# Attention's first value products issued later in a group, with ten probability buffers in place of eight

### What does this kernel compute?

```python
# x (4, 512, 128), 16 heads of 8 channels
attn = jnp.where(band, q @ k.T * scale, -inf)          # |i - j| <= 128
local_out = softmax(attn) @ v
topk_out = softmax(q @ k_t.T * scale) @ v_t            # 128 keys picked per head
global_out = softmax(q @ k_g.T * scale) @ v_g          # the first 64 keys
out = (local_out + topk_out + global_out) / 3.0
return out @ Wo.T + bo
...
x = x + _L0_attn_a_ref(_layernorm(x), ...)
x = x + _L0_ffn_ref(_layernorm(x), ...)
x = x + _L0_attn_b_ref(_layernorm(x), ...)
x = x + _L0_ffn_ref(_layernorm(x), ...)
```

### What does the change do?

Row 0's value products are issued at unit 7 in place of 5, and row 1's at unit 10 in place of 9. The products of rows 2, 3 and 4 stay at units 13, 17 and 21, those of row 5 at unit 1 of the next group. The ring of probability buffers has ten in place of eight; a unit's exponential thus waits for the value products of the unit ten before it, and not eight before it.

```diff
@@ -53,7 +53,8 @@
-PT_RING = 8
+PT_RING = 10
+PV_AT = {7: 0, 10: 1, 13: 2, 17: 3, 21: 4}
@@ -2080,9 +2081,9 @@
                     p2(g, r, n)
                     for v in scored_beside(g, u):
                         p1(*divmod(v, UNITS_Q))
-                    if n == 1 and r:
-                        pv(g, r - 1)
-                    elif n == 1 and g:
+                    if u in PV_AT:
+                        pv(g, PV_AT[u])
+                    elif u == 1 and g:
                         pv(g - 1, T + 1)
                     if u == qk_at(g) and g + 2 < NG:
                         transpose_qk(g + 2)
```

### What did one profiled run look like?

One profiled execution on the slowest core, in us unless ns is written; L12 is line 12 of the kernel. 1 busy time (PEld: TensorE's weight loads), 2 busy tenths in 40 slices (PEclk: granted clock), 3 DMA queues, 4 the chain that ended last, 5 costly groups with the idle time before them and its releaser, 6 DMA issues.

```text
span 568.8 us, 13123 instructions
## 1 busy us (share of the span) xinstructions
PE 490.3 (86%) x4267; PEld 305.5 (54%) x4267; DVE 389.4 (68%) x1400; ACT 354.9 (62%) x835; POOL 311.7 (55%) x464
## 2 busy tenths in 40 slices
PE   7999899877768888988789999989989696889886
PEld 3577667666434344445445544544555242658764
DVE  4876795459795698798878797776887570235225
ACT  7577665776118666667666687567656456557653
POOL 3411264556599975483099878598063442345440
PEclk9999999998988999999999999999999799999999
DMA  7997012754300000000000000001000104555506
GB/s 222 364 359 230 7 43 97 250 193 127 89 2 16 5 12 13 14 4 13 12 6 14 13 13 6 28 18 34 10 10 17 38 24 138 173 184 181 181 15 184
DMA packets 47539, 47.78 MB, mean 84 GB/s; under 512 B 10323, under 2 KB 39129, under 8 KB 47472
## 3 DMA queue, kind: packets, MB, share of 16 engines
q1 hardware_dynamic: 44464, 41.37, 23.0%
q0 software_dynamic: 3008, 5.58, 3.1%
HBM read 11.32 MB, written 19.48 MB: 54 GB/s over the span
## 4 chain that ended last, share of the span: by engine, by line
PE 63%; DVE 15%; issue 10%; ACT 8%; DMA 2%; POOL 1%; another core or an unknown queue 0%; SPq 0%; DVEq 0%; ACTq 0%; POOLq 0%
PE BANK L1825 6%; PE BANK L1924 6%; PE BANK L1793 5%; PE BANK L2011 4%; PE BANK L1901 4%; PE BANK L1781 4%; PE BANK L1873 3%; PE BANK L1927 3%; PE BANK L1930 3%; DVE QST L1454 2%; PE BANK L1730 2%; PE BANK L1878 2%; PE BANK L1896 2%; PE BANK L2149 2%; PE BANK L1808 2%
## 5 line engine op out<-in xcount | busy, mean ns | idle before, releaser
L1106 ACT ACTIVATE PT<-BANK 128x256 f32<-128x256 f32 (+2 forms) x352 | 162.3, 488 | 103.8 <-PE BANK L1901 75.9
L714 POOL TENSOR_SCALAR OH<-IOTA,POS 128x128 bf16<-128x128 bf16 x240 | 140.6, 618 | 5.7 <-DVE OH L1569 4.5
L1449 DVE CUSTOM_DVE_ANT_0 XN_a<-BANK,BANDQ 128x256 f32<-128x256 f32 (+1 forms) x128 | 62.4, 487 | 33.5 <-PE BANK L1873 26.6
L1449 DVE CUSTOM_DVE_ANT_0 XN_c<-BANK,BANDQ 128x384 f32<-128x384 f32 (+1 forms) x128 | 62.4, 488 | 17.8 <-PE BANK L1873 13.1
L722 POOL TENSOR_TENSOR SUM<-NRM 128x128 f32<-128x128 f32 x16 | 7.3, 459 | 107.2 <-DVE NRM L1470 107.2
L1924 PE MATMUL BANK<-PT,V 128*32 128x256 f32 (+1 forms) x512 | 48.4, 449 | 8.9 <-ACT OS L1115 8.3
L1454 DVE TENSOR_REDUCE QST<-BANK 128x4 f16<-128x512 f32 x64 | 42.4, 691 | 11.1 <-PE BANK L1878 10.8
L746 POOL DMA_INDIRECT yt_late<-QKV,IDY_late x31 | 30.3, 978 | 32.2 <-DVE QKV L1327 25.4
L1825 PE MATMUL BANK<-XNT_ALL,W 128*128 128x512 f32 x96 | 45.3, 596 | 0.0
L923 ACT ACTIVATE PT<-BANK 128x512 f32<-128x512 f32 x48 | 27.6, 598 | 20.7 <-PE BANK L1825 18.5
L1896 PE MATMUL BANK<-BANDK,IDB 128*128 128x256 bf16 x128 | 35.3, 276 | 5.2 <-issue 2.8
(11 more groups left out here) (363 smaller groups left out, 1290.6 us busy)
## 6 DMA issues: line engine op xcount, KB each, us to landing
xs_late<-W SPq DMA_DIRECT2D x1, 6984.0 KB, 37.9
xs_early<-W SPq DMA_DIRECT2D x1, 4680.0 KB, 18.0
KZB<-W SPq DMA_DIRECT2D x16, 256.0 KB
KZC<-W SPq DMA_DIRECT2D x15, 256.0 KB
PT<-W SPq DMA_DIRECT2D x11, 256.0 KB
QKV<-xs_late SPq DMA_DIRECT2D x31, 72.0 KB
W<-w SPq DMA_DIRECT2D x2, 1024.0 KB, 8.6
QKV<-xs_early SPq DMA_DIRECT2D x23, 72.0 KB
```

Of the source, the lines that this page charges most:

```text
L714: last = nc.gpsimd.tensor_scalar(OH[g % 2][:, i, t, :], IOTA[:, :], POS[:, t, c:c + 1], None, ALU.is_equal)
L1106: nc.scalar.activation(PT[u % PT_RING][:, 0:w], P2_BANK[u % SCORE_RING][:, 0:w], ACT.Exp, scale=SCALE).then_inc(S["exp_done"], 1)
L1449: nc.vector.tensor_tensor_reduce(out=JUNK[v % 2][:, 0:n], in0=P1_BANK[v % SCORE_RING][:, 0:n], in1=BANDQ[:, off:off + n], scale=1.0, scala ...
```

### How fast was the old version?

| | before |
|---|---|
| time, median of 3 | 573.74 us |
| time of the profiled execution | 570.56 us |
| span of the profiled execution | 568.8 us |
| PE busy | 490.3 us (86%) |
| DVE busy | 389.4 us (68%) |
| ACT busy | 354.9 us (62%) |
| POOL busy | 311.7 us (55%) |
| chain that ended last | PE 63%, DVE 15%, issue 10%, ACT 8% |

### What was predicted before the run?

No engine saturated; PE nearest its limit, losing short waits in its fixed order. Gains of 0.2 to 0.3 us in 15 groups, 3 to 4.5 us, less about 1 for DVE: likeliest 3 us, giving 570.7 us, between 567.0 and 575.0.

### Faster or slower?

Change in run time: +0.41%.

The change made the kernel slower, by a little: 575.04 us (median of 42 runs, 571.63 to 578.25) against 572.51 us before (median of 42 runs beside them, 567.85 to 575.83), a ratio of 1.0041 with a 95% interval of 1.0028 to 1.0055. The prediction was 570.7 us with a chance of 0.50 on faster; 575.04 lies just outside its range of 567.0 to 575.0. Each ratio in this document is estimated from the runs together with its interval; it differs a little from the quotient of the two medians (1.0044 here), which lies inside the interval in every case. One run in all, of the changed kernel with its stores issued later, fell into a slower state (595.60 us at a lower granted clock) and is left out of its times.

What follows compares the result with a forecast made beforehand.

Steps and rivals of the forecast that it cites:

- The wait for the output copy, 8.3 us in 13 places, is filled.: At unit 5, PE's first value product waits for ACT's output copy; two units of scores go ahead and fill the gap.
- 13.3 us of waits for exponentials: Over the run, value products on PE were said to wait 13.3 us more for exponentials.
- That is worth 3 to 4.5 us, less 1 for DVE.: Attention loop: 0.2 to 0.3 us gained in 15 groups, about 1 us lost to waits for DVE's maxima.
- the one foreseen: Unit 7's scores need unit 4's exponential, which ends about 0.25 us after the old wait's end; PE waits some 0.5 us.
- the 3 us forecast: Whole kernel: the likeliest gain, 3 us, with 0.50 chance of being faster by over 0.5%.
- nearly all of the 0.64 us comes back: Groups where unit 6 carries more work: nearly all of PE's 0.64 us idle before the first value product is regained.
- The second row's move is worth little.: Row 1's move puts one unit ahead of a product that waits for an exponential anyway: worth little.
- The two buffers only loosen a wait that ACT hardly has.: Probability ring: two added buffers loosen a wait ACT hardly has, as its idle ends on PE's scores.
- The way to the other side: Later products crowd between units 7 and 13, ACT's scores come 0.3 us later per group: 577 us; slower, chance 0.10.

### Why was the prediction wrong?

**The main cause.** The change is slower because one of the products that it moves shifts eight indirect stores of POOL against PE's order, and such stores hold up the semaphores of other engines. With row 1's value products moved from unit 9 to unit 10 in group 13 alone, and nothing else, the kernel took 1.0062 of its time before (interval 1.0029 to 1.0094). With the whole new order except that one move it took 0.9994 (0.9964 to 1.0023). The full change took 1.0041. In the traces, the three intervals from the output copy of group 12 to that of group 15 take 55.2 to 57.0 us with group 13's row 1 at unit 9 and 60.3 to 60.6 with it at unit 10, whatever the order elsewhere. With the stores of groups 13 and 14 issued behind the loop they take 44.8 us in the old order and 45.0 in the new one. That is 3.3 to 5.4 us lost against 1.0 us won in the groups ahead, and the measured time rose by 2.5 us.

**How the move does it.** In groups 9, 10, 13 and 14 POOL issues indirect DMA stores of rows for the experts, eight of them in group 13. At unit 9 PE also transposes the group before's output for the norm, behind row 1's products. With these at unit 10 the transposes go ahead of them. POOL follows the norm: its first store of group 13 begins 4.28 us after the transposes before and 4.25 after. But PE's matmuls that gather keys and values, at unit 13, now start 3.89 us after the transposes and not 3.03. So the distance from the gathering to the first store shrinks from 1.25 us to 0.36, and the stores begin before the gathering has ended.

| kernel | gathering starts, us | first store, us | distance | PE idle in group 13, us | copy of group 12 to 13, us | 12 to 15, us |
|---|---|---|---|---|---|---|
| before | 436.82 | 438.07 | 1.25 | 4.0 | 23.92 | 55.2 |
| ten buffers, old order | 438.58 | 439.84 | 1.26 | 4.6 | 24.82 | 57.0 |
| new order, old in row 1 of group 13 | 437.92 | 439.17 | 1.25 | 4.0 | 23.94 | 57.0 |
| after | 437.85 | 438.21 | 0.36 | 3.6 and 2.2 | 27.15 | 60.3 |
| new order, eight buffers | 441.09 | 441.46 | 0.37 | 3.8 and 2.2 | 25.73 | 60.6 |
| old order, new in row 1 of group 13 | 437.04 | 437.40 | 0.36 | 3.6 and 1.9 | 26.83 | 60.6 |

In six traces, every short distance has two stands of PE over 1 us between these two copies, and every long one has one. That the distance itself decides, and not something else that goes with the move, wasn't tried: no run moved the stores alone by 0.9 us. After the change the granted clock is 0.66 between 440 and 450 us (0.83 before). It is 0.50, the level of 1.2 GHz, from 444 to 448 us, behind 3.6 us in which PE stood still, and 1.00, that of 2.4 GHz, from 456 us on. The Trainium skill, TensorE: Matmul & The Clock Gate, in its Part 1, says that an idle array is put back to half clock; the trace agrees. A stand can thus be paid twice, as idle time and as slow matmuls behind it. It isn't each time: with the new order and eight buffers the clock was full again behind the second stand (1.00 from 455 to 460 us), and there the interval is 25.73 us and not 27.15.

**"The wait for the output copy, 8.3 us in 13 places, is filled."** Right. PE's idle time ahead of the local value products fell from 8.9 us to 0.2. The prediction also read 13.3 us of waits for exponentials ahead of them. That was a misreading: 13.2 of it stands on PE's weight loads, which run beside its matmuls, and the matmuls themselves waited 0.6 us for all else than the copy.

**"That is worth 3 to 4.5 us, less 1 for DVE."** The mechanism was right and the term too large. Where the clock has no chance dip on the way (three traces of the old order, two of the new), the stretch from the last copy that ACT makes ahead of the first group to group 12's output copy takes 260.21 to 260.23 us in the old order and 259.21 to 259.25 in the new one: 1.0 us in thirteen intervals. Most of these get 0.12 to 0.34 us shorter (19.56 to 19.38 and 17.76 to 17.42, for example), but three get longer, by 0.23, 0.51 and 0.74 us (19.04 to 19.27, 20.80 to 21.31 and 18.45 to 19.19, the last of which the interval behind it gives back). PE's waits between 190 and 430 us after the change show what took the old wait's place:

```profile
PE BANK L1874 <- DVE QST L1455: 3.2, 4, 0.8
PE BANK L1940 <- DVE XN_g L1253: 2.8, 2, 1.6
PE BANK L1897 <- ACT PT L1107: 2.7, 11, 0.3
...
PE BANK L1731 <- ACT KALL L953: 1.8, 4, 0.5
```

The third row is the one foreseen: scores (unit 7's) wait for an exponential, some 0.25 us each, in 11 places. It is probably larger than the row says. Over the same code, from ACT's last copy ahead of the first group to group 12's output copy, PE's idle time fell from 29.2 us (ten buffers, old order) to 24.9 us (after), which is more than the 3 us forecast. But its busy time rose from 231.0 to 234.3 us with the same matmuls and the clock at 1.00. As the ends of matmuls are modelled, short waits can stand there as busy time; how much of the 3.3 us they are isn't shown. Ahead of the band matmuls, with which a unit of local scores begins, waits for exponentials grew over the whole span, weight loads included, as these two lines show, before and after:

```profile
  ACT PT L1106: 12.0, 24
  ACT PT L1107: 31.4, 65
```

The first row, waits for DVE's maxima, is where the prediction took off 1 us. With the other row of this kind (2.0 us) they are 5.2 us, and were 5.8 before: that wait didn't grow, and what DVE adds stands in the second row. The second and fourth were missed. The transposes of the norm, now ahead of row 1's products, run into a bank that DVE has not left (1.2 us in two places before, 2.8 after). The projection's matmuls at unit 6 of some groups (line 1731) now arrive before ACT's key copy has freed their bank; the prediction counted these groups as the ones where nearly all of the 0.64 us comes back.

**"The second row's move is worth little."** This is the step that failed: a term put at nothing. It was judged by its own wait for exponentials. What else stood at unit 9 and 10, and what follows it on another engine, was not looked at; with that one move alone, the interval between group 12's and group 13's output copies grew by 2.9 us, from 23.92 to 26.83.

**"The two buffers only loosen a wait that ACT hardly has."** Right. Ten buffers with the old order took 0.9991 (0.9969 to 1.0013).

**The way to the other side** was named as scores that reach ACT 0.3 us later in every group. Nothing of the kind shows: groups 0 to 12 became faster by 1.0 us together. That its 3 us come near to the rise of 2.5 us that was measured is luck.

**What stays open.** Why an indirect store of POOL holds up other engines' semaphores wasn't isolated. The Trainium skill, SBUF — State Buffer, in "SBUF: two separate sides", tells of a case in which VectorE keeps GpSimd from writing descriptors. Here POOL kept its pace of 0.97 us per store, and what came late were PE's semaphores, for ACT as for DVE, so that case doesn't account for it. Nor is it settled what happens behind group 13's output copy. From there to group 15's, the three traces with the new order in those groups take 33.1, 33.2 and 34.9 us, the two with the old order throughout 31.3 and 32.2, and that with the old order but for group 13's row 1 takes 33.7. With the stores moved away it is 27.5 (new order) and 27.6 us (old order). So the stores of group 14 and the loads that follow them have a part in it. Part of it also comes from group 13, whose move alone took this stretch from 31.3 or 32.2 us to 33.7. One trace of each kernel can't tell whether the new order loses anything more there; which product would matter wasn't tried.

### What carries over to other kernels?

A product moved by one slot passes everything else in that slot. List what it passes, and what other engines do as a consequence of that, before pricing its own wait. A filled wait is worth what is left when the next wait in line has taken its part; here 8.3 us of waits gave 1.0 us of time. Count it in the distance between two fixed points of the code, since idle time alone fell by 4.3 us there. And ask what indirect stores of POOL run beside: sixteen of them, with what follows from them, cost the attention loop over 10 us. Putting them behind it was no cure, as the kernel then took 592.57 us against 575.54.

### What did the runs show of the hardware?

Semaphores raised by PE came up to 4.6 us late after the change while POOL issued indirect stores at 1.27 us apiece, and ACT and DVE, which waited for them, stood still together (idle 5.44 and 5.46 us, until 449.94 and 449.97). Before it one came 5.4 us late: transposes of PE ended at 442.63 us, their semaphore was raised at 448.00, and ACT's copy that waited for it started at 448.02. In the traces before and after, all stretches between 200 and 480 us in which recorded semaphores of PE come over 1 us late begin beside such stores, those of groups 9 and 10 (at 365 and 383 us) included, and no recorded semaphore of ACT comes over 1 us late there. With the sixteen stores and the loads that follow them behind the loop, its last three intervals took 44.83 us, and 55.20 with them. Whether PE stood still once or twice went with 0.9 us of distance between its gathering matmuls and the first store, in six traces.
